# A fused eight-core transformer kernel: one common order of all steps, given as places in a table, with other identity matmuls and other waits of the score matmuls

### What does this kernel compute?

```python
def _attention(x, wq, wk, wv, wo, cos, sin, causal_bias):
    q, k, v = x @ wq, x @ wk, x @ wv          # 16 heads of queries, 4 of keys and values
    q = q * c + _rot_half(q) * sn
    k = k * c + _rot_half(k) * sn
    scores = jnp.einsum('bhqd,bhkd->bhqk', q, k) / 8 + causal_bias
    attn = jax.nn.softmax(scores, axis=-1)
    return jnp.einsum('bhqk,bhkd->bhqd', attn, v).transpose(...) @ wo

def _moe(x, wr, wg, wu, wd):
    ...                                        # best 2 of 8 experts, weighted
    for e in range(8):
        h = jax.nn.silu(x @ wg[e]) * (x @ wu[e])
        out = out + comb[..., e:e + 1] * (h @ wd[e])
    return out

for l in range(4):
    x = x + _attention(_rms(x, ln1_w[l]), ...)
    x = x + _moe(_rms(x, ln2_w[l]), ...)
```

### What was edited?

The slots are kept only as a list of the steps that exist. A new table `PLACES` gives each step its index in the common order; `in_places` sorts by it. Thus every engine emits the same steps in another order. `FILL` names 17 places, 16 of them new, with 110 identity matmuls in place of 89 at 14, besides 4 that stay near the end. `rows` waits for the high part of its keys and the low part of its own pair of heads, and no more for the second pair's; the first score block of a sweep waits for the last of the low parts that the sweep reads.

```diff
+PLACES = {
+    "masks": (1, 24),
+    "context_high": (0, 147),
+    "ln_stats": (2, 7, 73, 107, 114, 156, 239, 286, 298, 349, 368, 460),
...
+    "block": (454, 459, 478, 490, 492, 516, 520, 524, 541, 557, 561, 569, 692, 696, 704, 706, 727, 731, 742, 744, 755, 757,
...
+    "own_wo": (2107, 2119, 2133, 2147),
+}
+
+
+def in_places(steps):
+
+    left = {part: list(places) for part, places in PLACES.items()}
+    placed = sorted((left[part].pop(0), part, key) for part, key in steps)
+    assert [place for place, _, _ in placed] == list(range(len(steps))) and not any(left.values())
+    return [(part, key) for _, part, key in placed]
+
+
+STEPS = in_places(transformer_steps())
...
 FILL = {
-    ("project", 3, 3, 1, 0): 9, ("project", 3, 1, 2, 1): 7, ("values", 77): 7, ("maxima", 4, 0): 7,
-    ("rows", 41, 0): 2, ("context_rows", 4, 3): 10, ("ln_features", 4, 1): 3, ("context_rows", 0, 1): 1,
-    ("project", 3, 0, 2, 2): 4, ("values", 3): 1, ("project", 3, 2, 1, 3): 4, ("turn2", 0, 0): 28, ("rows", 25, 0): 2,
-    ("up3", 1): 4, ("turn_probs3",): 4,
+    ("context_rows", 0, 0): 2, ("ln_features", 2, 1): 11, ("values2", 1, 5): 1, ("gate3", 1): 1, ("input3", 1): 14,
+    ("gate3", 3): 20, ("turn3", 2): 3, ("context_turn", 4, 0): 3, ("context_rows", 4, 3): 9, ("maxima", 4, 1): 5,
+    ("context_scores", 4, 1, 4): 1, ("features", 0, 1, 0): 5, ("project", 0, 1, 1, 0): 2, ("features", 2, 1, 1): 14,
+    ("features", 3, 0, 1): 7, ("project", 3, 0, 1, 0): 6, ("features", 3, 1, 2): 6, ("turn_probs3",): 4,
 }
...
+def last_low(l, g, h):
+
+    if l == LAST:
+        return max([number("low", l, g, 1, KEYS)] + [number("low", l, g, OWN_HALF, j) for j in (PAIR0, PAIR1)])
+    return max(number("low", l, g, h, j) for j in (KEYS, PAIR0, PAIR1))
...
 def rows(i, pair):
-                if l == LAST:
-                    pe.wait_ge(low_ready, number("low", l, g, 1, KEYS))
-                    pe.wait_ge(low_ready, number("low", l, g, OWN_HALF, PAIR1))
-                else:
-                    pe.wait_ge(low_ready, number("low", l, g, qt // TPH, PAIR1))
+                pe.wait_ge(high_ready, number("high", l, g, 1 if l == LAST else qt // TPH, KEYS))
+                pe.wait_ge(low_ready, number("low", l, g, OWN_HALF if l == LAST else qt // TPH, (PAIR0, PAIR1)[pair]))
...
 def score_block(b):
+                if b == FIRST_BLOCK[i]:
+                    pe.wait_ge(low_ready, last_low(l, g, qt // TPH))
                 pe.matmul(to, k_high[:, g, tok(kb)], q, start=True, stop=False)
```

More of the change, by code:

```diff
@@ L407, in transformer_steps @@
     return [(part, key) for _, part, key in sorted(steps, key=lambda s: s[0])]
-STEPS = transformer_steps()
+PLACES = {
+    "masks": (1, 24),
+    "context_high": (0, 147),
+    "ln_stats": (2, 7, 73, 107, 114, 156, 239, 286, 298, 349, 368, 460),
+    "ln_rsqrt": (3, 10, 77, 109, 119, 157, 242, 289, 301, 352, 369, 463),
+    "keys_high": (5, 205),
+    "ln_norm": (4, 12, 85, 110, 123, 159, 247, 292, 303, 354, 371, 509),
+    "x_high": (8, 19, 91, 117, 130, 163, 306, 357),
+    "ln_features": (6, 16, 88, 115, 128, 162, 304, 356),
+    "context_low": (13, 230),
+    "x_low": (9, 21, 93, 120, 131, 169, 308, 358),
+    "constants": (51,),
+    "keys_low": (15, 232),
+    "context_rows": (11, 22, 31, 39, 315, 321, 367, 372),
+    "spread": (18, 25, 27, 195, 224, 226),
+    "context_max": (17, 26, 35, 43, 318, 322, 370, 377),
+    "maxima_out": (32, 55, 326, 382),
+    "place": (23, 29, 33, 198, 227, 233),
+    "maxima": (30, 53, 325, 381),
+    "context_scores": (34, 36, 42, 44, 47, 60, 62, 71, 74, 79, 328, 329, 332, 333, 343, 386, 391, 394, 404, 410),
+    "absolute_sums": (14,),
+    "context_probs": (37, 40, 45, 48, 50, 64, 69, 75, 80, 82, 330, 331, 334, 337, 346, 390, 396, 406, 413, 415),
+    "context_values": (49, 52, 54, 57, 59, 67, 81, 83, 84, 87, 336, 339, 347, 350, 353, 398, 421, 428, 430, 437),
+    "mean": (28,),
+    "mean_scale": (38,),
+    "context_normal": (61, 90, 355, 441),
+    "context_features": (68, 97, 361, 447),
+    "context_turn": (65, 94, 359, 444),
+    "query_weights_high": (78,),
+    "absolute_max3": (46,),
+    "stage_out": (70, 99, 108, 151, 228, 281, 296, 345, 363, 446),
+    "values_of2": (89, 104),
+    "add": (72, 103, 112, 153, 236, 285, 297, 348, 366, 451),
+    "ternary": (41, 58),
+    "values_of2_out": (105, 121),
+    "turn_max3": (56,),
+    "query_weights_low": (98,),
+    "matrix_max3": (63,),
+    "spread_max3": (66,),
+    "ternary_up": (96, 102, 122, 124),
+    "scales3": (76,),
+    "relu": (100, 106, 125, 127),
[39 rows of a table added]
+    "aw_high": (287, 341, 338, 327, 639, 634, 767, 886, 1176, 1192, 1308, 1350, 1736, 1720, 1866, 1802),
+    "aw_low": (351, 374, 360, 340, 655, 716, 800, 889, 1245, 1241, 1322, 1420, 1767, 1833, 1868, 1821),
+    "square": (373, 529, 601, 693, 977, 1055, 1117, 1215, 1503, 1573, 1633, 1735, 1928, 1985, 2149),
+    "rsqrt": (375, 533, 602, 695, 982, 1058, 1119, 1217, 1506, 1576, 1636, 1740, 1930, 1986, 2150),
+    "scale": (376, 548, 603, 708, 987, 1064, 1123, 1220, 1517, 1577, 1640, 1779, 1931, 1987, 2151),
+    "tokens": (379, 562, 605, 714, 998, 1070, 1128, 1243, 1524, 1584, 1647, 1795, 1933, 1990, 2153),
+    "features": (378, 558, 604, 711, 995, 1067, 1125, 1238, 1521, 1581, 1643, 1793, 1932, 1989, 2152),
+    "tokens_low": (380, 567, 608, 725, 1026, 1094, 1132, 1254, 1541, 1610, 1649, 1805, 1935, 1992, 2158),
+    "project": (383, 384, 389, 401, 458, 402, 417, 412, 434, 435, 450, 472, 477, 486, 571, 580, 585, 598, 606, 617, 622, 664,
[5 rows of a table added]
+    "rotate": (385, 387, 392, 405, 411, 422, 436, 438, 466, 481, 488, 491, 574, 582, 589, 610, 631, 637, 667, 700, 718, 741,
[4 rows of a table added]
+    "rope": (388, 395, 399, 409, 416, 426, 439, 445, 470, 487, 493, 500, 578, 588, 593, 615, 635, 642, 721, 728, 738, 752,
[4 rows of a table added]
+    "high": (397, 400, 408, 418, 423, 431, 449, 465, 485, 494, 506, 511, 587, 594, 597, 641, 653, 661, 729, 739, 745, 762,
[4 rows of a table added]
+    "ones_beside_values": (393,),
+    "low": (403, 407, 414, 424, 432, 453, 462, 474, 517, 522, 526, 553, 595, 596, 660, 668, 669, 677, 734, 746, 751, 769, 787,
[4 rows of a table added]
+    "values_out": (464, 420, 600, 726, 865, 1009, 1164, 1247, 1370, 1451, 1703, 1770, 1837, 1973, 2025, 2009),
+    "rows": (419, 425, 440, 442, 452, 457, 473, 476, 489, 499, 510, 512, 538, 539, 546, 555, 676, 682, 688, 694, 703, 709,
[5 rows of a table added]
+    "max": (427, 429, 443, 448, 468, 471, 484, 495, 497, 505, 513, 532, 540, 543, 554, 559, 680, 685, 691, 697, 705, 712, 730,
[5 rows of a table added]
+    "shift": (433, 475, 480, 508, 515, 536, 550, 565, 687, 702, 717, 747, 808, 826, 852, 872, 912, 927, 938, 962, 971, 994,
+        1006, 1027, 1198, 1222, 1252, 1268, 1314, 1345, 1375, 1390, 1433, 1439, 1448, 1486, 1493, 1512, 1530, 1546, 1715,
+        1743, 1771, 1800, 1819, 1846, 1864, 1896, 2043, 2071, 2098, 2125),
+    "block": (454, 459, 478, 490, 492, 516, 520, 524, 541, 557, 561, 569, 692, 696, 704, 706, 727, 731, 742, 744, 755, 757,
[6 rows of a table added]
+    "probs": (456, 461, 483, 501, 503, 518, 527, 530, 544, 560, 566, 572, 699, 701, 707, 710, 732, 735, 750, 753, 758, 764,
[6 rows of a table added]
+    "select_x": (455,),
+    "values": (467, 469, 496, 504, 507, 528, 531, 534, 551, 564, 573, 576, 713, 715, 719, 720, 748, 749, 774, 776, 780, 796,
[6 rows of a table added]
+    "normalise": (479, 502, 519, 535, 537, 563, 577, 579, 722, 782, 810, 811, 845, 887, 913, 930, 968, 970, 1004, 1008, 1028,
+        1030, 1043, 1044, 1256, 1302, 1312, 1352, 1394, 1398, 1430, 1457, 1474, 1480, 1519, 1522, 1544, 1547, 1561, 1562,
+        1751, 1809, 1830, 1870, 1875, 1895, 1914, 1917, 2074, 2102, 2127, 2144),
+    "turn": (482, 514, 523, 542, 545, 568, 581, 584, 737, 792, 816, 853, 855, 893, 945, 947, 978, 984, 1012, 1018, 1031, 1035,
+        1045, 1047, 1262, 1311, 1323, 1357, 1408, 1410, 1458, 1465, 1494, 1502, 1528, 1536, 1551, 1553, 1563, 1565, 1765,
+        1812, 1841, 1876, 1885, 1900, 1918, 1920, 2085, 2115, 2129, 2145),
+    "out": (498, 521, 525, 547, 556, 570, 583, 586, 770, 798, 821, 857, 869, 896, 950, 952, 981, 986, 1015, 1022, 1033, 1037,
+        1046, 1049, 1290, 1320, 1326, 1372, 1412, 1425, 1461, 1468, 1499, 1513, 1534, 1538, 1555, 1558, 1564, 1567, 1768,
+        1825, 1849, 1880, 1887, 1905, 1919, 1922, 2091, 2117, 2131, 2146),
+    "w_high": (549, 552, 575, 607, 611, 613, 625, 647, 1077, 1078, 1095, 1097, 1108, 1114, 1122, 1147, 1597, 1601, 1611, 1614,
+        1635, 1638, 1641, 1665),
+    "wo": (590, 964, 1050, 1484, 1568, 1924),
+    "add_attn": (599, 974, 1054, 1498, 1572, 1927),
+    "w_low": (591, 592, 620, 628, 630, 632, 645, 650, 1084, 1099, 1101, 1106, 1124, 1127, 1129, 1170, 1606, 1612, 1617, 1618,
+        1642, 1646, 1648, 1670),
+    "route": (609, 1010, 1073, 1532, 1590, 1934, 2154),
+    "top": (614, 1013, 1076, 1535, 1594, 1936, 2155),
[3 rows of a table added]
```

(23 more changed lines are left out.)

### What does the profiler show before the change?

One profiled execution on the slowest core, in us unless ns is written; L12 is line 12 of the kernel. 1 busy time (PEld: TensorE's weight loads), 2 busy tenths in 40 slices (PEclk: granted clock), 3 DMA queues, 4 the chain that ended last, 5 costly groups with the idle time before them and its releaser, 6 DMA issues.

```text
span 802.8 us, 15962 instructions; the slowest of 8 cores (788.8 to 802.8 us)
## 1 busy us (share of the span) xinstructions
PE 671.3 (84%) x5857; PEld 556.9 (69%) x5857; DVE 515.9 (64%) x1432; ACT 342.2 (43%) x741; POOL 271.4 (34%) x387
## 2 busy tenths in 40 slices
PE   4978798367878889788999878999978889699878
PEld 3867575136756777667898667789957669456768
DVE  4443665775785696867588886766977635662442
ACT  2312264121545355655445665543546432352321
POOL 6223541211563144655204554620255220431000
PEclk9986998569969899999999999999999988688768
DMA  7200000002060000000050000003200004500320
GB/s 216 74 1 1 0 2 1 0 0 86 1 183 3 1 24 14 13 2 22 8 156 23 15 13 1 3 28 107 63 13 25 1 28 124 192 1 2 86 72 4
DMA packets 13285, 32.29 MB, mean 40 GB/s; under 512 B 2917, under 2 KB 6143, under 8 KB 13082
## 3 DMA queue, kind: packets, MB, share of 16 engines
q1 hardware_dynamic: 13210, 31.28, 13.2%
HBM read 31.21 MB, written 0.07 MB: 39 GB/s over the span
## 4 chain that ended last, share of the span: by engine, by line
PE 61%; DVE 16%; issue 11%; POOL 6%; ACT 5%; DMA 0%; SPq 0%; POOLq 0%; DVEq 0%; ACTq 0%
PE psum L1417 6%; PE psum L1484 5%; PE psum L1076 4%; PE psum L1078 4%; PE psum L1077 4%; PE psum L1510 4%; PE psum L1357 3%; PE psum L1055 3%; PE psum L1444 3%; DVE negmax L2284 3%; DVE q_parts L2272 3%; PE psum L1385 2%; PE psum L1392 2%; PE psum L1153 2%; POOL rot_cos L1014 2%
## 5 line engine op out<-in xcount | busy, mean ns | idle before, releaser
L1761 ACT ACTIVATE probs_block<-psum 128x512 f32<-128x512 f32 x136 | 80.4, 598 | 97.1 <-PE psum L1392 95.5
L1026 POOL TENSOR_TENSOR q_shift<-ident,negmax 64x256 fp32r<-64x256 f32 x104 | 66.4, 638 | 108.4 <-issue 61.9
L2284 DVE TENSOR_REDUCE negmax<-psum 128x2 f32<-128x1024 f32 (+3 forms) x104 | 87.6, 848 | 20.5 <-PE psum L1367 10.2
L1417 PEld LDWEIGHTS psum<-v_ones,probs_block 128*64 128x64 f32 x2176 | 72.9, 143 | 28.5 <-issue 22.6
L1013 POOL TENSOR_TENSOR rot_sin<-rot_sin,rope 128x256 f32<-128x256 f32 x80 | 60.5, 757 | 84.2 <-DVE rot_sin L2257 83.2
L1417 PE MATMUL psum<-v_ones,probs_block 128*64 128x65 f32 x2176 | 83.7, 231 | 0.0
L1357 PE MATMUL psum<-k_high,q_parts 128*128 128x512 f32 (+3 forms) x208 | 58.6, 365 | 21.8 <-DVE negmax L2284 15.9
L2272 DVE TENSOR_TENSOR q_parts<-rot_cos,q_parts 64x256 fp32r<-64x256 f32 (+1 forms) x112 | 60.0, 535 | 19.1 <-ACT q_parts L1753 17.3
L1385 PE MATMUL psum<-q_parts,k_high 128*128 128x512 f32 x136 | 63.9, 470 | 4.2 <-DVE y L2328 2.6
L1014 POOL TENSOR_TENSOR rot_cos<-rot_cos,rot_sin 128x256 f32<-128x256 f32 (+1 forms) x88 | 64.6, 735 | 6.9
L1392 PE MATMUL psum<-q_shift,k_low 128*128 128x512 f32 x136 | 60.6, 446 | 1.1 <-POOL q_shift L1026 1.1
(11 more groups left out here) (385 smaller groups left out, 1638.3 us busy)
## 6 DMA issues: line engine op xcount, KB each, us to landing
stream<-in_expert_w SPq DMA_DIRECT2D x32, 384.0 KB, 3.5
stream<-in_expert_w SPq DMA_DIRECT2D x8, 768.0 KB, 6.9
aw<-in_attn_w SPq DMA_DIRECT2D x16, 224.0 KB, 2.6
wo_sb<-in_wo SPq DMA_DIRECT2D x4, 512.0 KB, 3.5
rope<-in_rope SPq DMA_DIRECT2D x1, 1024.0 KB, 5.1
nv_space<-in_nvw SPq DMA_DIRECT2D x1, 768.0 KB, 10.5
work<-in_l1wq SPq DMA_DIRECT2D x1, 512.0 KB
work<-in_l1wk SPq DMA_DIRECT2D x1, 512.0 KB
```

The costliest lines, as they stand in the source:

```text
L1417: mm = pe.matmul(bank[5 + i % 2][mine, h * VC:(h + 1) * VC], probs_block[:, b % PBUFS, tok(h)][:, mine], v_ones[:, g, kb, :], start=first ...
L1761: nc.scalar.activation(probs_block[:, b % PBUFS, :], bank[2 + b % SBUFS], ACT.Exp).then_inc(block_exp, 1)
L2284: nc.vector.tensor_reduce(negmax[:, i % 3, 2 * pair:2 * pair + 2], scores, AX.X, ALU.max, negate=True).then_inc(max_done, 1)
```

### How fast was the old version?

| what | value |
|---|---|
| time, median of 3 runs | 804.74 us (804.64 to 808.91) |
| the profiled execution: span of its slowest core | 802.8 us (cores 788.8 to 802.8) |
| granted TensorE clock, mean, die 0 and die 1 | 0.901 and 0.912 |
| PE busy | 671.3 us (84%), 5857 matmuls |
| DVE busy | 515.9 us (64%) |
| ACT, POOL busy | 342.2 us (43%), 271.4 us (34%) |
| chain that ended last | PE 61%, DVE 16%, issue 11%, POOL 6%, ACT 5% |

### What was expected?

TensorE was taken to bound the kernel, busy 671.3 of 802.8 us. From 804.7 us, less 10 (order), less 1 (narrower waits), plus 2 (identity matmuls), less 5 (clock), it forecast about 791 us, range 773 to 807.

### Did it help?

Faster: a run takes 10.1% less time than it did.

| what | before | after |
|---|---|---|
| time, median | 804.69 us (804.33 to 808.91) | 725.18 us (722.61 to 726.78) |
| ratio, 95% interval | | 0.8986 (0.8948 to 0.9023) |
| span of the profiled execution | 802.8 us | 720.5 us |
| PE busy | 671.3 us | 629.3 us |
| PE standing still (span less busy) | 131.5 us | 91.2 us |

The account below looks back on a forecast made before the run.

Parts of the forecast that it names:

- That TensorE bounds the kernel: Whole kernel: TensorE busy 671.3 of 802.8 us; the change pays from the other 131.5 us and by TensorE's clock.
- That the order would take a quarter, 10 us, of the three largest movable waits of TensorE: TensorE's waits for maxima (15.9 us), normalised rows (12.1) and scaling of normed rows (12.9): a new order saves 10 us.
- That the clock would give 5 us: Two slow stretches at clock 0.68 and 0.65, with 16.3 and 15.0 us of matmuls: at 0.8, 5 us less.
- That 21 more identity matmuls would cost 2 us: Identity matmuls on TensorE, 93 to 114: at most 9.5 us, but mostly falling into holes, so 2 us of cost.
- That the narrower waits are worth about 1 us by themselves and let steps stand elsewhere: Row scores' 2.9 us wait for query parts: 1 us saved; true use is letting steps stand elsewhere.
- The way to the slower side: Engine queues: waits move rather than go, maxima wait grows by half, identity matmuls cost 9.5 us; about 817 us, slower 0.17.

### Why the prediction had the direction right and the size wrong

The main cause of the measured 79.5 us is the new common order itself, on all engines together. With the old order put back, and the new waits and the new identity matmuls kept, the kernel took 813.9 us, 1.012 times the time of before, where the whole change took 725.2 us, 0.899 times. The identity matmuls are a small part: without 110 of the 114 the changed kernel took 733.1 us.

- **That TensorE bounds the kernel, and that the change pays by its standing still and by its clock:** this held. The span of the slowest core fell by 82.3 us, of which 40.3 us are standing still (131.5 to 91.2) and 42.0 us busy time (671.3 to 629.3).
- **That the order would take a quarter, 10 us, of the three largest movable waits of TensorE (for the maxima, for the normalised rows of the attention output and for the scaling of normed rows, 40.9 us in sum):** this step failed, in its share and in what it counted. The three fell to 17.5 us, by 23.4, and the other 17 us of the 40.3 came from waits that the sum had left out: of projections for their bank, for instance, from 6.6 to 1.3 us. What takes such waits away is seen in one kind of step: by the mean times of the matmuls, the turn of a sweep's output stood a median of 2.5 us of TensorE work behind the sweep's last product in the old list, and 5.0 us in the new one. With the turns alone put back to a median of 3.0 us the wait at them went from 2.0 to 9.2 us and the time from 725.2 to 730.9 us. No wait at the turns was longer than 2.9 us before, which fits that some 2.5 us more of other work ahead of them covered most of it.
- **That the clock would give 5 us:** this step failed by the most. It let only the identity matmuls raise the clock, and only in two slow slices of 20 us, to 0.8; the order had no part in it. TensorE's busy time without identity matmuls fell from 642.9 to 598.6 us, by 44.3. If the clock was at 0.50 or at 1.00 all the time, an estimate from the mean clock and the span of each profile is that about 177 us passed at the lower level before (2 x 0.11 x 802.8) and about 62 us after (2 x 0.043 x 720.5).

  The runs show two causes. In the four small layers the clock was 0.85 before, 0.85 with the new order and 4 of the 114 identity matmuls, 0.83 with all 114 in the old order, and 0.93 with both. In the some 400 us behind the small layers, up to the attention of the third transformer layer, it was 0.96 before, 0.99 with the new order and those 4 alone, and 1.00 with the whole change. In that stretch standing still went from 11.4% to 6.1%, and 25.6 us less of it came with 19.8 us less of busy time. So there the waits that went were paid twice, and the forecast counted them once. The Trainium skill's page "TensorE: Matmul & The Clock Gate", in "HAM oscillation — how this bites in real kernels", describes how waits between groups of matmuls, for DMAs there, throttle the clock, so that the matmuls behind each wait run slowly; in this stretch the trace agrees in direction, with less standing still and the clock up to 1.00.

  It is no rule for every wait: with the turns alone put back TensorE stood still for 8.5 us more, and its busy time did not rise (628.0 against 629.3 us). Nor does the sum of standing still set the clock: with the other engines' order new and a third of TensorE's put back, TensorE stood still for 140.7 us, against 131.5 before, at a clock of 0.942 on the slowest core, against 0.890.
- **That 21 more identity matmuls would cost 2 us, and bring the 5 us of the clock:** the net was small, as forecast, but it hung on the order. All 110 together gave some 8 to 10 us in the new order (733.1 to 725.2 us), and 57 of them lay in a stretch with much standing still: from 100 to 203.4 us TensorE stood still for 29.7 us without them, at a granted clock of 0.77, and for 22.5 us with them, at 0.93. In the old order, with the narrower waits, they gave nothing (813.9 us). The 21 more were not run by themselves.
- **That the narrower waits are worth about 1 us by themselves and let steps stand elsewhere:** not against it: with them and the new identity matmuls the old order was no faster (ratio to before 1.012, from 1.0002 to 1.0239). In the new list the first row scores of 11 of 52 sweeps stand ahead of the split of the second pair of heads, in the old list of one. The new order with the old waits was not run, so what they allow is not measured.
- **The way to the slower side, that waits move rather than go, since a step put early holds up what stands behind it:** it did not happen to the change, but it happened to both half changes. With TensorE's order new and the other engines' about half put back, the kernel took 822.2 us, and TensorE waited 9.7 us for split weights and 21.0 us for projected banks. With the others' order new and a third of TensorE's put back, it took 802.5 us, as long as before (ratio 0.998). In both, VectorE waited some 30 us for the last products of the sweeps (30.9 and 30.3 us, and 13.6 with the whole change). So neither a list with TensorE's order alone nor one with the other engines' alone kept any of the gain. The two mixed lists were made by a rule and not fitted, so they suggest that the engines' orders must fit each other, and do not show that no better mix exists.

The gain is spread over the whole list: with the new order for the first 470 of 2,159 steps alone the kernel took 779.4 us. Which of the other moves are worth how much, beside that of the turns, stays open; only that one was measured by itself.

### What carries over to other kernels?

When many waits of some 1 to 3 us, each for another engine's result, are spread over the span, do not estimate a new order by a share of the longest three: take all standing still as the upper end of what an order can reach (here 40.3 of 131.5 us went), and count the busy time at the lower clock beside it. An offset in slots that is the same for every sweep leaves it to chance how much work stands between a result and its reader; a place of its own for each step lets a result have as much other work before its reader as there is at that point. Move the queues of all engines together: an order that was good as a whole was worth nothing here when one engine kept it and the others were put back towards the old one.

### What did the runs show of the hardware?

The lower clock did not double the recorded time of a matmul. The same product, 512 columns of bf16 in the 4-bit layer (columns of the group: busy us, mean ns), before and after:

```profile
L1279 PE MATMUL psum<-wT_bf,xqT_bf 128*128 128x512 bf16 x8 | 4.5, 614 | 1.2 <-ACT sgate L1690 0.7 <-issue 0.5
```

```profile
L1493 PE MATMUL psum<-wT_bf,xqT_bf 128*128 128x512 bf16 x6 | 2.3, 381 | 0.7 <-ACT xqT_bf L2039 0.7
```

It took a mean of 614 ns before, and 381 ns after (two of its eight records are missing there), a factor of 1.6. The granted clock was 0.50 at all eight before and 1.00 at all six after. The stretch of the first two before, and of two of those after, in the columns of the stretches above:

```profile
133.00:134.20 1.20, 1.12 (x4) 0.13 (x2) 0.00 (x0) 0.47 (x1) 0.00 (x0) 0.50 0.00 0
```

```profile
123.20:124.20 1.00, 1.00 (x6) 0.38 (x5) 0.93 (x3) 0.43 (x2) 0.00 (x0) 1.00 0.00 0
```

The Trainium skill's page "TensorE: Matmul & The Clock Gate", in "Single matmul latency", gives the latency as a constant and the columns over the clock; an estimate from its figures for 512 columns is 609 ns at 1.2 GHz and 379 ns at 2.4 GHz, and the trace agrees with both. After, 35 identity matmuls stand among the steps of this layer, ahead of some of these products; before, 4.
